# A mixture-of-experts layer on eight cores: b2 and the transposes moved out of the FFN's borders, x1's bf16 copy made on chip, the last half by slot tiles

**Profile.** The page is one execution under the profiler, slowest core; times in us unless marked ns, Lnnn a source line. Parts: engine busy times, 40 slices in busy tenths (PEclk is TensorE's granted clock), DMA queues, the critical chain, the costliest instruction groups (busy, mean ns, idle before and its releaser), DMA issues.

```text
span 1142.0 us, 12963 instructions; the slowest of 8 cores (1125.8 to 1142.0 us)
## 1 busy us (share of the span) xinstructions
PE 1011.2 (89%) x4947; PEld 455.3 (40%) x5039; DVE 198.5 (17%) x584; ACT 277.8 (24%) x419; POOL 190.1 (17%) x232
## 2 busy tenths in 40 slices
PE   4873019999999999999999999999999999999993
PEld 2331014444444444444444444444444444434441
DVE  3467740000100120012001200110000100010642
ACT  1333004401331023101320133013401340124732
POOL 1045030200312030201220032002200320021001
PEclk9665559999999999999999999999999999999997
DMA  9959999999999999999999999999999899999981
GB/s 288 330 152 221 222 174 170 173 190 173 173 162 185 172 169 162 181 171 163 165 178 172 159 165 174 175 155 175 162 186 172 130 165 185 172 174 193 312 293 74
DMA packets 39245, 210.45 MB, mean 184 GB/s; under 512 B 4432, under 2 KB 4816, under 8 KB 22160
## 3 DMA queue, kind: packets, MB, share of 16 engines
q0 software_dynamic: 28544, 165.70, 84.8%
q1 hardware_dynamic: 10352, 43.72, 11.4%
q10 hardware_dynamic: 288, 0.17, 0.1%
HBM read 306.07 MB, written 37.75 MB: 301 GB/s over the span
## 4 chain that ended last, share of the span: by engine, by line
PE 85%; DVE 5%; issue 3%; DMA 2%; POOL 1%; ACT 1%; SPq 0%; DVEq 0%; ACTq 0%; POOLq 0%
PE bank L670 39%; PE bank L691 39%; PE bank L696 2%; DVE sq_scr L867 2%; DMA ring<-woT 2%; PE bank L647 1%; ACT exT L1102 1%; PE bank L479 1%; PE bank L473 1%; DMA exg<-x1bf,idx 1%; POOL outsb L414 0%; DVE ring L789 0%; DVE ring L793 0%; POOL exg L376 0%; POOL exT L408 0%
## 5 line engine op out<-in xcount | busy, mean ns | idle before, releaser
L670 PE MATMUL bank<-exT,ring 128*128 128x512 bf16 x2007 | 453.0, 386 | 15.5 <-ACT exT L1102 12.9
L691 PE MATMUL bank<-ring,big 128*128 128x512 bf16 x2000 | 452.8, 379 | 2.6 <-issue 0.2
L670 PEld LDWEIGHTS bank<-exT,ring 128*128 128x128 bf16 x2048 | 202.0, 99 | 261.4 <-issue 30.6
L691 PEld LDWEIGHTS bank<-ring,big 128*128 128x128 bf16 x2048 | 194.9, 98 | 236.1 <-issue 12.7
L1113 ACT ACTIVATE big<-bank,b1f 128x512 bf16<-128x512 f32 x256 | 175.8, 687 | 287.4 <-PE bank L670 283.2
L368 POOL DMA_DIRECT2D ring<-w x128 | 74.0, 588 | 487.2 <-PE bank L670 220.7
L1102 ACT ACTIVATE exT<-bank 128x1024 bf16<-128x1024 bf16 x32 | 32.5, 1023 | 457.5 <-PE bank L647 457.5
L954 DVE TENSOR_SCALAR outsb<-bank,G 128x512 f32<-128x512 f32 x56 | 42.0, 750 | 503.7 <-PE bank L696 503.7
L376 POOL DMA_INDIRECT exg<-x1bf,idx x32 | 33.1, 1035 | 131.7 <-DVE idx L937 82.3
L936 DVE COPY dg<-bank 128x20 f32<-128x20 f32 x8 | 1.4, 178 | 280.6 <-DMA x1acc<-outsb,idx 248.2
L392 POOL DMA_INDIRECT x1acc<-outsb,idx x28 | 44.5, 1588 | 8.5 <-issue 6.4
(11 more groups left out here) (166 smaller groups left out, 318.0 us busy)
## 6 DMA issues: line engine op xcount, KB each, us to landing
ring<-w POOLq DMA_DIRECT2D x128, 1024.0 KB, 29.2
ring<-x1acc SPq DMA_DIRECT2D x16, 512.0 KB, 15.2
out<-ring SPq DMA_DIRECT2D x16, 512.0 KB, 9.8
big<-xT SPq DMA_DIRECT2D x3, 2048.0 KB, 17.3
ring<-x SPq DMA_DIRECT2D x3, 2048.0 KB, 24.0
x1acc<-ring SPq DMA_DIRECT2D x3, 2048.0 KB, 26.1
x1bf<-ring POOLq DMA_DIRECT2D x3, 1024.0 KB, 28.8
big<-xT SPq DMA_DIRECT2D x2, 1024.0 KB, 10.5
```

The lines of the kernel that those rows point to most:

```text
L670: mm = tensor.matmul(bank[kk % 2][:], slot[gi % RING][:, kt, 128 * jj:128 * (jj + 1)], exT2[e % 2][:, kt * KSEL:(kt + 1) * KSEL], start=(k ...
L691: mm = tensor.matmul(PS4[sN][:], h1T(8 * q + f)[:, 128 * sN:128 * (sN + 1)], slot[gi % RING][:, f, :], start=(q == 0 and f == 0), stop=False)
```

**Starting point.**

| what | value |
|---|---|
| time, median of 3 runs | 1142.23 us (1141.3 to 1144.31) |
| the profiled execution: its own time / its span on the slowest core | 1143.6 us / 1142.0 us |
| spans of the eight cores | 1125.8 to 1142.0 us |
| PE busy | 1011.2 us (89%) |
| DVE, ACT, POOL busy | 198.5, 277.8, 190.1 us (17, 24, 17%) |
| share of PE in the chain that ended last | 85% |
| W1 matmuls (L670) / W2 matmuls (L691) / b2 matmuls (L696), busy | 453.0 / 452.8 / 24.6 us |
| matmul of the first expert / last matmul of the last (starts) | 173.66 / 1123.96 us |
| PE waited longest in the front for | selection's counts 32.6 us, first gather 13.8 us |
| POOL: first group's normalization; then x's last cast | 58.93 to 64.62 us; 66.00 us |
| DMA queue of POOL | 165.70 MB, 84.8% of 16 engines' span |

**Reference program.**

```python
x = _layernorm(x + attn(x))                 # linear attention with elu+1 features, one head of 64
# FFN: 8 experts, each takes the 512 tokens with the highest gate (expert choice)
Sm = swapaxes(softmax(einsum('bsh,eh->bse', x, Wg)), 1, 2)
G, I = top_k(Sm, 512)
ex  = take_along_axis(x[:, None], I[..., None], axis=2)
h1  = gelu(einsum('bekh,ehf->bekf', ex, W1) + b1[None, :, None, :])     # 1024 -> 4096
out = einsum('bekf,efh->bekh', h1, W2) + b2[None, :, None, :]           # 4096 -> 1024
out = G[..., None] * out
new_x = zeros_like(x).at[arange(b)[:, None, None], I].add(out)
x = _layernorm(x + new_x)
```

**Change tried.** The bias b2: one row is multiplied by a column of ones into a free PSUM bank during W1 (two matmuls for each expert), VectorE copies that to SBUF as a [128, 1024] tile, fills the output buffer with G x b2 ahead of the evictions, and the evictions add to it. The transposes of the next expert move one piece earlier. In the last expert the second half runs tile by tile, each with all four pieces. The front: GpSimd casts x's last group ahead of the first normalization, requests four weight pieces as soon as x has landed, and makes x1's bf16 copy itself, which SyncE then stores.

```diff
@@ sync
                 sync.dma_start(out=x1acc[512 * g:...], in_=xn[g]).then_inc(s_x1st[g], 16)
+                sync.wait_ge(s_nb, 4 * (g + 1))
+                sync.dma_start(
+                    out=x1bf[512 * g:512 * (g + 1), :].rearrange("(c p) d -> p c d", p=128),
+                    in_=x1b[g]).then_inc(s_x1b, 16)
@@ gpsimd
+                if g < 2:
+                    gpsimd.wait_ge(s_gx, 3)
+                else:
+                    gpsimd.wait_ge(s_q, g + 1)
                 gpsimd.wait_ge(s_norm, 4 * (g + 1))
-                gpsimd.dma_start(
-                    out=x1bf[512 * g:512 * (g + 1), :].rearrange("(c p) d -> p c d", p=128),
-                    in_=xn[g]).then_inc(s_x1b, 16)
+                for c in range(4):
+                    gpsimd.tensor_copy(x1b[g][:, c, :], xn[g][:, c, :]).then_inc(s_nb, 1)
 
             cast_hi(1)
             cast_hi(2)
+            cast_hi(3)
+            gpsimd.wait_ge(s_xn[3], 16)
+            for gi in range(4):
+                wload(gi)
             norm(0)
-            cast_hi(3)
             norm(1)
-            gpsimd.wait_ge(s_xn[3], 16)
-            wload(0)
-            wload(1)
             norm(2)
-            wload(2)
-            wload(3)
-            norm(3)
+            gpsimd.wait_ge(s_del, 4 * NG)
             wload(4)
             wload(5)
+            gpsimd.wait_ge(s_x1st[1], 16)
+            wload(8)
+            wload(9)
+            norm(3)
             gpsimd.wait_ge(s_x1b, 16 * NG)
             gathers(0)
@@ tensor
+            def t_b2(e, hh):
+                tensor.wait_ge(s_b2p, 16 * (e + 1))
+                if 2 * e + hh > 0:
+                    tensor.wait_ge(s_b2c, 2 * e + hh)
+                tensor.matmul(bank[7][:], ones_b[:], b2bf[0:1, 512 * hh:512 * (hh + 1)],
+                              start=True, stop=True).then_inc(s_b2m, 1)
+
+            def t_last_half():
+                e = E - 1
+                for i in range(NS):
+                    sN = S_ORDER[1][i]
+                    tensor.wait_ge(s_vffn, e * V_FFN + sN + 1)
+                    for q in range(4):
+                        gi = e * NPC + 12 + q
+                        tensor.wait_ge(s_wld[gi % RING], 16 * (gi // RING + 1))
+                        for f in range(8):
+                            mm = tensor.matmul(PS4[sN][:],
+                                               h1T(8 * q + f)[:, 128 * sN:128 * (sN + 1)],
+                                               slot[gi % RING][:, f, :],
+                                               start=(q == 0 and f == 0),
+                                               stop=(q == 3 and f == 7))
+                    mm.then_inc(s_tffn, 4 if i == 0 else 1)
                 for g8 in range(8):
+                    if g8 == 3 or g8 == 5:
+                        t_b2(e, (g8 - 3) // 2)
                 for hh in range(2):
+                    if e == E - 1 and hh == 1:
+                        t_last_half()
+                        continue
-                                                   start=(q == 0 and f == 0), stop=False)
+                                                   start=(q == 0 and f == 0),
+                                                   stop=(q == 3 and f == 7))
                             if q == 3:
-                                mm = tensor.matmul(PS4[sN][:], ones_b[:],
-                                                   b2bf2[e % 2][0:1, 512 * hh:512 * (hh + 1)],
-                                                   start=False, stop=True)
                                 mm.then_inc(s_tffn, 1)
-                        if hh == 1 and e + 1 < E:
-                            t_exT(e + 1, q)
+                        if e + 1 < E and hh == 0 and q == 3:
+                            t_exT(e + 1, 0)
+                        if e + 1 < E and hh == 1 and q < 3:
+                            t_exT(e + 1, q + 1)
@@ vector
+            def b2_copy(e):
+                for hh in range(2):
+                    hs = slice(512 * hh, 512 * (hh + 1))
+                    vector.wait_ge(s_b2m, 2 * e + hh + 1)
+                    vector.tensor_copy(b2bc[:, hs], bank[7][:]).then_inc(s_b2c, 1)
+
+            def b2_fill(e):
+                vector.wait_ge(s_b2c, 2 * e + 2)
+                for sN in range(NS):
+                    vector.tensor_scalar(outsb[:, sN, :], b2bc[:], G2[e % 2][:, sN:sN + 1],
+                                         None, ALU.mult).then_inc(s_b2v, 1)
             for e in range(E - 1):
                 picks(e + 1)
+                b2_copy(e)
                 slots_of(e + 1)
+                ...
+                b2_fill(e)
                 ...
-                        vector.tensor_scalar(outsb[:, sN, 512 * hh:512 * (hh + 1)],
-                                             PS4[sN][:], G2[e % 2][:, sN:sN + 1],
-                                             None, ALU.mult).then_inc(s_vffn, 1)
+                        vector.scalar_tensor_tensor(outsb[:, sN, hs], PS4[sN][:],
+                                                    G2[e % 2][:, sN:sN + 1], outsb[:, sN, hs],
+                                                    ALU.mult, ALU.add).then_inc(s_vffn, 1)
@@ vector, last expert
-            EARLY_CH = 12
+            EARLY_CH = 8
+            b2_copy(E - 1)
+            vector.wait_ge(s_xsel, 16 * NS)
+            vector.wait_ge(s_b2c, 2 * E)
+            for sN in range(NS):
+                xs = xsel[sN // 2][:, sN % 2, :]
+                vector.scalar_tensor_tensor(xs, b2bc[:], G2[(E - 1) % 2][:, sN:sN + 1], xs,
+                                            ALU.mult, ALU.add).then_inc(s_b2v, 1)
```

More of the change, by code:

```diff
@@ L100, in build_program @@
                            for i in (8, 10, 12)]
+        x1b = [t.rearrange("p (c d) -> p c d", d=D)
+               for t in (big0[:, 0:4096], big0[:, 4096:8192], exT2[0][:], exT2[1][:])]
         x2 = ring[:, 2:10, :].rearrange("p s f -> p (s f)").bitcast(F32).rearrange(
@@ L179, in build_program @@
         b1f = sb("b1f", [128, E, FT])
-        b2bf2 = [sb(f"b2bf{i}", [1, D], BF16) for i in range(2)]
+        b2bf = sb("b2bf", [1, D], BF16)
+        b2bc = sb("b2bc", [128, D], BF16)
         cb = sb("cb_s", [128, 1060], BF16)
@@ L271, in build_program @@
         s_x1b = sem("s_x1b")
-        s_x1st = sem("s_x1st")
+        s_nb = sem("s_nb")
+        s_x1st = [sem(f"s_x1st{g}") for g in range(NG)]
         s_probT = sem("s_probT")
@@ L286, in build_program @@
         s_wld = [sem(f"s_wld{i}") for i in range(RING)]
-        s_b2p = [sem("s_b2a"), sem("s_b2b")]
+        s_b2p = sem("s_b2p")
+        s_b2m = sem("s_b2m")
+        s_b2c = sem("s_b2c")
+        s_b2v = sem("s_b2v")
         s_tffn = sem("s_tffn")
@@ L346, in _ @@
                     out=x1acc[512 * g:512 * (g + 1), :].rearrange("(c p) d -> p c d", p=128),
-                    in_=xn[g]).then_inc(s_x1st, 16)
+                    in_=xn[g]).then_inc(s_x1st[g], 16)
+                sync.wait_ge(s_nb, 4 * (g + 1))
+                sync.dma_start(
+                    out=x1bf[512 * g:512 * (g + 1), :].rearrange("(c p) d -> p c d", p=128),
+                    in_=x1b[g]).then_inc(s_x1b, 16)
             sync.wait_ge(s_gsc, 16 * NS * (E - 1))
@@ L381, in b2load @@
             def b2load(e):
[L382 to L385, removed]
+                if e > 0:
+                    gpsimd.wait_ge(s_b2m, 2 * e)
+                gpsimd.dma_start(out=b2bf[:], in_=b2_d[e:e + 1, :]).then_inc(s_b2p, 16)
             def scatter_adds(e):
@@ L400, in _ @@
             b2load(0)
-            b2load(1)
             def cast_hi(g):
@@ L439, in _ @@
             wload(7)
-            gpsimd.wait_ge(s_x1st, 16 * NG)
-            for gi in range(8, RING):
+            for g in range(NG):
+                gpsimd.wait_ge(s_x1st[g], 16)
+            for gi in range(10, RING):
                 wload(gi)
@@ L449, in _ @@
                     gathers(e + 1)
-                if k == 12 and e + 2 < E:
-                    b2load(e + 2)
+                if k == 8 and e + 1 < E:
+                    b2load(e + 1)
             gpsimd.wait_ge(s_ext, NS * E)
@@ L674, in _ @@
                         mm.then_inc(s_tffn, 1)
-                tensor.wait_ge(s_b2p[e % 2], 16 * (e // 2 + 1))
                 if e > 0:
@@ L946, in _ @@
                 picks(e + 1)
+                b2_copy(e)
                 slots_of(e + 1)
+                if e > 0:
+                    vector.wait_ge(s_gsc, 16 * NS * e)
+                else:
+                    for g in range(NG):
+                        vector.wait_ge(s_x1st[g], 16)
+                b2_fill(e)
+                vector.wait_ge(s_b2v, NS * (e + 1))
                 for hh in range(2):
@@ L950, in _ @@
                         sN = S_ORDER[hh][i]
-                        if hh == 0 and i == 0 and e > 0:
-                            vector.wait_ge(s_gsc, 16 * NS * e)
+                        hs = slice(512 * hh, 512 * (hh + 1))
```

(8 more changed lines are left out.)

**After the run.** New time over old: 0.9878, so faster.

The changed kernel takes 1130.06 us in the median (1125.6 to 1132.0) against 1141.76 us before on the same chip; the ratio is 0.9878, with a 95% interval of 0.9843 to 0.9912. That is 12 us less by the medians and 14 by the ratio, where 41 were forecast: faster, but outside the range of 1091 to 1116 us.

The account below looks back on a forecast made before the run. TensorE was taken to set the end from about 174 to 1124 us. The sum was 1142 - 21 - 11 - 10 - 1 = 1099 us, put at 1101 since the clock may keep part of its dip; range 1091 to 1116 us.

Parts of the forecast that it names:

- 48 fewer b2 matmuls at 0.44 us: TensorE's stream: 64 b2 matmuls leave, 16 come in earlier, at 0.44 us each; 21 us less.
- the border's wait of 1.58 us: Between experts, TensorE's wait for ScalarE's copy after the last transposes goes, seven times: 11 us less.
- the clock's dip of 1.6 us: Behind the border's wait, the granted clock's fall to 0.62 or 0.66 goes at six borders: 10 us less.
- their part of the sum: Experts 0 to 6: the b2, border and clock terms, 18 + 11 + 10 us.
- the front nets to nothing within 4 us: Front: x's last cast comes sooner, normalizations, bf16 copies and x1bf store later; put at nothing, within 4 us.
- the end gains 1 us: Last expert: the last half by tiles frees ScalarE for the last tile, 1 us by estimate.
- the new VectorE work has room: VectorE (DVE): the work added by the change fits; no time was put on it.
- the DMA's load does not matter: Weight loads: a piece lands 29 us after its request, the ring asks about 100 us ahead; no TensorE wait expected.
- The rival: Busy DMA can't bring pieces faster, TensorE waits for weights; with a later first gather 1148 us; slower given 0.04.

**Why the forecast of faster was right and its size was wrong.**

The main cause of the shortfall: the change makes TensorE's part of an expert 6 us shorter, and at that pace the experts ask for more than the DMA delivers (175 GB/s against 173). The queue's delay grows from expert to expert, a weight piece's landing from 29.9 to 44.6 us on the slowest core, and the scatter-add of the second last expert lands up to 52 us after its request instead of some 20. The last expert's additions, statistics and evictions stand behind that scatter, and TensorE waits 5 to 28 us for a free bank before its last half, a wait that the forecast did not have; on the slowest core the last expert's matmuls take 26.6 us longer than before. With 1 MB of 20 taken from each of six experts' transfers, and nothing else changed, the wait was gone on all cores of the profiled execution and the kernel took 1103.8 us instead of 1130, close to the 1101 forecast.

Point by point:

- That 48 fewer b2 matmuls at 0.44 us, the border's wait of 1.58 us and the clock's dip of 1.6 us all leave TensorE's stream: right, and in size. An expert went from 119.5 to 113.5 us; 2.6 + 1.6 + 1.6 = 5.8 were forecast. Experts 0 to 6 together became 39.4 us shorter, as their part of the sum said (18 + 11 + 10).
- That the clock's dip goes when the idle time goes: it came out so. The granted clock is 1.00 over all borders after the change, 0.62 before on the slowest core. But the idle time alone does not make the dip: in the kernel before TensorE stood idle for the same 1.6 us at each of the seven borders of each of the eight cores, and the clock fell at 38 of the 56, on one core at none. The b2 matmuls and the last transposes left the border with the idle time, and no run tells them apart. The lower level came back where the new idle time is: 0.50 for 4.6 us behind the 27 us wait, so that the last half took 30.6 us; in the run in which it did not wait it took 27.8.
- That the front nets to nothing within 4 us: right, -2.5 us between the two slowest cores, and nothing in the mean of the eight (first W1 matmul at 171.4 us in both). x1's bf16 store did come later than the indices (gather at 156.9 us, indices at 153.1), as feared.
- That the end gains 1 us: 1.7 us, from the last matmul on.
- That the new VectorE work has room: true while the scatter lands in time (with the lighter transfers the same work let TensorE wait nowhere), and false behind a late one. The step did not ask what VectorE's queue stands behind. In the last expert the b2 additions are put first and wait for x1acc's rows, so an eviction that TensorE needs waits for a scatter, a gather, 4.8 us of additions and 15 us of statistics. Before the change this chain, then without the additions, ended about 2 us early: VectorE's first eviction, at 1088.7 us, waited for its matmul.
- That the DMA's load does not matter, since a piece lands 29 us after its request and the ring asks 100 us ahead: this step failed, and it is the one that cost the range. It is true of the weight pieces: TensorE never waits for one, not even at 53 us. But the scatter goes through the same queue and has no such lead, and the sum has no term for it; it measured 26.6 us on the slowest core. The rival (DMA engines that are busy all through can't go faster) was named in the prediction with the wrong victim, the weights. What the new pace asks, 175 GB/s, was not compared with the 169 GB/s that came before the change.

The two halves of the cause were tried apart. With the last half in banks of its own TensorE did not wait at all, and the kernel took 1124.6 us; with the evictions ahead of the statistics it took 1125.0 us. In both the time from the request of the late gather to the end is 8 to 9 us shorter than the changed kernel's 88.4 (means of the cores), and the rest of the lateness stays, as VectorE's chain behind the scatter then ends last. Making TensorE slower by 24 us, with matmuls that do nothing, gave 1125.0 and 1130.1 us, the changed kernel's time: what TensorE gains above the DMA's pace is given back at the end.

The Trainium skill, "HBM Reference", section "Specifications (TRN2)", gives about 358 GB/s for each core when both cores of a pair stream. By an estimate from the pieces' fp32 source and the scatters' reads and writes, an expert's 19.9 MB stand for some 39 MB of HBM traffic, 342 GB/s at 113.5 us. No run here shows whether HBM or the DMA engines set the 173 GB/s, and that stays open; the spans by pair, below, would fit a share in common, but don't show it.

Also open is why the queue grows more on some cores than on others, and why the experts begin up to 6 us apart from one core or execution to another (171.2 us on the slowest core of the changed kernel, 176.9 on that of the run with separate banks), which moves the last scatter with it.

**What to carry to other kernels.**

Before you make the bounding engine faster, ask what rate of transfer its new pace needs, and compare that with the rate that the trace shows while the DMA share is near 1.00. Here a deep prefetch hid the shortage from the engine, and it came out at what shares the queue without a lead, a scatter and all that is chained to it. A landing time that grows from stage to stage was the sign, long before anything waited. And where an engine works through its instructions in the program's order, don't put work that waits for late data ahead of evictions that another engine needs.

**What the runs showed of the hardware that I had not expected.**

The cores fall behind by pairs. In four executions of the changed kernel one core of every neighbouring pair (0 and 1, 2 and 3, and so on) ends 8 to 19 us after the other: 1109.5 and 1125.0, 1101.5 and 1118.5, 1121.5 and 1102.6, 1108.7 and 1121.9 us in the profiled one, and which of the two it is changes between executions. With lighter transfers the pairs lie within 4 us. By the Trainium skill, "HBM Reference", section "Specifications (TRN2)", two cores share the bandwidth of an HBM domain; it does not say that the shares differ, and what the pairs share here was not tried. In the kernel before one pair lies 15.2 us apart (1125.8 and 1141.0), but there the later core began its experts 5 us later and has a clock dip at six borders where the other has none.

The same code with the same idle time did not always lower TensorE's clock. Of the 56 borders of the kernel before, 38 show a granted clock of 0.57 to 0.61 in the 4 us behind the idle 1.6 us, the others 1.00; a border with a dip costs 1.7 us more. The core that ended first has none (a border of its own: the window, its us, busy us of the engines, clock, DMA share, GB/s):

```profile
404.00:412.00 8.00, 6.97 (x33) 3.22 (x34) 2.65 (x4) 2.62 (x4) 1.59 (x3) 1.00 1.01 171
```

So six dips on the slowest core are some 10 of the 16 us by which it ended later than that core. What decides between the two is not shown.

A DMA busy share of about 1.00 said little about the slack: it reads 1.02 with a queue that grows at 173 GB/s, 1.00 with one that drains at 169, and 0.98 to 1.02 through the experts of the kernel before, whose queue kept up.
